# A shorter preparation: batch 0 alone, with the other statistics, the phasor and the layer 1 modulation moved into later stages

**Trace summary.** How to read it: one execution, slowest core, us unless ns; L and a number is a source line. 1 busy time by engine, 2 the same in 40 slices (tenths; PEclk the granted TensorE clock), 3 DMA queues, 4 the chain that set the end, 5 groups by cost and what they waited for, 6 DMA issues and landing times. The chain is left out here.

```text
span 2163.2 us, 26653 instructions
## 1 busy us (share of the span) xinstructions
PE 1578.9 (73%) x8736; PEld 1245.2 (58%) x8736; DVE 1306.0 (60%) x2656; ACT 831.9 (38%) x1437; POOL 639.3 (30%) x426
## 2 busy tenths in 40 slices
PE   2989898964988279999999002253099999999970
PEld 0534343423877268888888001143089999899960
DVE  6366766774666657777775658888234343434455
ACT  0575757562433144545443003021045344435320
POOL 1302020001144624444442744406611011111146
PEclk7888898986999689999999555555589999999985
DMA  6700000000011534444442330012212221222125
GB/s 215 265 1 1 1 0 0 1 1 30 1 39 39 180 132 145 145 145 145 145 145 88 89 125 0 0 40 76 87 65 89 81 79 39 81 73 87 55 80 165
DMA packets 116362, 171.85 MB, mean 79 GB/s; under 512 B 9912, under 2 KB 84024, under 8 KB 116032
## 3 DMA queue, kind: packets, MB, share of 16 engines
q1 hardware_dynamic: 104000, 137.37, 19.2%
q0 software_dynamic: 12288, 33.57, 4.9%
HBM read 108.73 MB, written 62.18 MB: 79 GB/s over the span
## 5 line engine op out<-in xcount | busy, mean ns | idle before, releaser
L2272 PE MATMUL ex_gp<-ex_hT,w_part 128*128 128x432 f32 x1152 | 251.5, 374 | 26.9 <-DVE ex_aT L2376 25.1
L2272 PEld LDWEIGHTS ex_gp<-ex_hT,w_part 128*128 128x128 f32 x1152 | 223.9, 197 | 42.9 <-DVE ex_aT L2376 31.0
L2025 POOL TENSOR_TENSOR w_part<-staging,w_part 128x2048 fp32r<-128x2048 f32 (+1 forms) x44 | 163.2, 3727 | 242.7 <-ACT w_part L2088 242.7
L2301 PE MATMUL ex_yp<-ex_aT,w_part 128*128 128x432 f32 x1152 | 231.7, 360 | 0.0
L2301 PEld LDWEIGHTS ex_yp<-ex_aT,w_part 128*128 128x128 f32 x1152 | 214.7, 188 | 9.1
L2330 ACT ACTIVATE ex_gp<-ex_gp 128x432 f32<-128x432 f32 x192 | 99.7, 519 | 298.2 <-PE ex_gp L2272 298.2
L2376 DVE TENSOR_TENSOR ex_aT<-ex_gp,ex_aT 128x432 fp32r<-128x432 f32 x192 | 114.0, 606 | 137.0 <-ACT ex_aT L2334 137.0
L2238 POOL TENSOR_TENSOR w_part<-staging,w_part 128x2048 fp32r<-128x2048 f32 x14 | 63.7, 4572 | 377.1 <-ACT w_part L2326 377.1
L1436 POOL DMA_INDIRECT slots<-dn_hall,put x128 | 134.8, 1053 | 134.8 <-DVEq L1745 97.7
L2132 DVE TENSOR_TENSOR ex_aT<-ex_a,ex_aT 128x512 fp32r<-128x512 f32 x92 | 160.0, 1740 | 2.3
L2070 PE MATMUL ex_dd<-w_part,ex_aT 128*128 128x256 f32 x1104 | 143.5, 286 | 1.5
(11 more groups left out here) (307 smaller groups left out, 3142.3 us busy)
## 6 DMA issues: line engine op xcount, KB each, us to landing
slots<-zero SPq DMA_DIRECT2D x70, 256.0 KB, 3.1
staging<-L_ffn_w SPq DMA_DIRECT2D x16, 1024.0 KB, 8.5
staging<-L_ffn_gate_w SPq DMA_DIRECT2D x23, 512.0 KB, 4.8
staging<-L_ffn_up_w SPq DMA_DIRECT2D x23, 512.0 KB, 5.9
staging<-L_ffn_down_w SPq DMA_DIRECT2D x23, 512.0 KB, 6.9
ex_rows<-slots SPq DMA_DIRECT2D x23, 512.0 KB, 3.9
y<-ex_ysb SPq DMA_DIRECT2D x23, 512.0 KB, 3.0
ex_rows<-slots SPq DMA_DIRECT2D x24, 432.0 KB
```

Source lines behind the costliest of these rows:

```text
L2025: i = pool.tensor_tensor(w_part[par][:, 1, c], staging[par][:, c], w_part[par][:, 0, c].bitcast(F32), ALU.subtract)
L2272: mm = pe.matmul(gp[f % NA][:, 0:BLK], w_part[s // NB1 % 2][:, pw, c:c + P], hT[:, ph, k, :], start=k == 0 and q == 0, stop=k == KD - 1 an ...
L2301: mm = pe.matmul(yp[j][:, 0:BLK], w[:, pw, c:c + P], aT[:, pa, k, :], start=k == 0 and q == 0, stop=k == FK - 1 and q == 2)
```

**Starting point.**

| | us |
|---|---|
| median of 3 runs | 2168.33 |
| the profiled execution: its time, its span | 2164.97, 2163.2 |
| first phasor operation starts, last ends (VectorE) | 2.43, 14.55 |
| modulation weights of both layers landed (ScalarE starts on them) | 12.35 |
| `modb` issued; median to landing (3,072 KB) | 36.30; 9.5 |
| last statistics operation in `setup` ends | 47.36 |
| first instruction of `attention` (GpSimd, SyncE) | 47.86 |
| loads of `dense_and_router`, layer 0: first issued, last (router weights) issued | 515.97, 517.97 |

**Task.**

```python
def layer(x, c, wmod, attn, ffn):                       # shortened
    mod = (silu(c) @ wmod).reshape(4, 6, 1, 256)        # c (4, 256), wmod (256, 1536)
    sa, ca, ga, sb, cb, gb = (mod[:, i] for i in range(6))
    ga, gb = [(2 * (g >= 0) - 1) * maximum(abs(g), 0.25) for g in (ga, gb)]
    x = x + ga * attn(layernorm(x) * (1 + ca) + sa)
    return x + gb * ffn(layernorm(x) * (1 + cb) + sb)
# layer 0: attn = cos/sin random-feature linear attention, 16 heads
# layer 1: attn = convolution with the powers of a complex number per column:
ph = exp(-(re**2 + im**2)) * exp(1j * arctan2(im, re))  # the "phasor"
```

**Patch.**

`setup` loads x of batch 0 first, then the layer 0 modulation weights and the attention weights, then the rest of x, the phasor's input and the router weights of both layers. It computes the layer 0 modulation and the statistics of batch 0 alone. The statistics of batches 1 to 3 stand at the start of VectorE's program in `attention`; the phasor's 62 operations are cut in five parts that stand behind steps 2, 4, 6, 8 and 9 of batch 0. The broadcast read of `modb` is issued in `attention`. GpSimd normalises batch 0 ahead of the constants instead of behind them. The layer 1 modulation, with its load of 1.5 MB, is computed in `combine`. The router weights and bias are no longer loaded in `dense_and_router`.

```diff
@@ build_program
+        rw = [sb(f"rw{l}", [P, KD, E]) for l in range(2)]
+        bias = sb("bias", [P, E])
+            env["w"] = {k: sb("at_" + k, [P, KD, D], stack=at) for k in ("wqT", "wkT", "wvT", "woT")}
@@ setup
         @block.sync
         def _(sp):
+            load_x(0)
+            load_modulation(sp, A, m, 0)
+            for k in env["w"]:
+                sp.dma_start(env["w"][k][:], A[k].rearrange("(k p) n -> p k n", p=P)).then_inc(env["w_loaded"], 16)
+            sp.wait_ge(env["x_loaded"], 16)
+            for b in range(1, BATCH):
+                load_x(b)
             sp.dma_start(env["par"][:], A["phasor"]).then_inc(env["par_loaded"], 16)
             for l in range(2):
-                sp.dma_start(ct[:, l], A[f"ct{l}"].rearrange("(k p) b -> p k b", p=P)).then_inc(loaded, 16)
-                sp.dma_start(wmod[:, l], A[f"L{l}_wmod"].rearrange("(k p) n -> p k n", p=P)).then_inc(loaded, 16)
-            sp.wait_ge(mods_ready, 1)
-            for l in range(2):
-                sp.dma_start(env["mod_rows"][l].ap(), mods[:, l].rearrange("b s d -> b (s d)")).then_inc(rows_stored, 16)
-            sp.wait_ge(rows_stored, 32)
-            sp.dma_start(env["modb"][:].rearrange("p b s d -> p (b s d)"),
...
-            sp.wait_ge(x_loaded, 64)
-            sp.wait_ge(env["mod_loaded"], 16)
+                sp.dma_start(env["rw"][l][:], A[f"rw{l}T"].rearrange("(k p) n -> p k n", p=P)).then_inc(env["rw_loaded"], 16)
+            sp.dma_start(env["bias"][:, :], A["L0_ffn_routing_bias"].rearrange("(o e) -> o e", o=1).to_broadcast([P, E])
+                         ).then_inc(env["rw_loaded"], 16)
+            store_modulation(sp, env, m, 0)
@@ setup, VectorE
             dve.memset(zero[:, :], 0.0)
-            phasor(dve, env)
...
-            dve.wait_ge(x_loaded, 64)
-            for b in range(BATCH):
-                batch_stats(dve, env, b)
+            dve.wait_ge(env["x_loaded"], 16)
+            batch_stats(dve, env, 0)
             mean_and_rstd(dve, env, 0)
+            modulation_rows(dve, m)
@@ new: the modulation of one layer
+def modulation_product(pe, m):
+    pe.wait_ge(m["silu_done"], 1)
+    for n in range(3):
+        for k in range(KD):
+            i = pe.matmul(m["ps"][:, n], m["ct"][:, k, :], m["wmod"][:, k, 512 * n:512 * n + 512],
+                          start=k == 0, stop=k == KD - 1)
+        i.then_inc(m["ps_ready"], 1)
+def modulation_rows(dve, m):
+    mods, sgn, step = m["mods"], m["sgn"], m["step"]
+    for n in range(3):
+        dve.wait_ge(m["ps_ready"], n + 1)
+        dve.tensor_copy(mods[:, 2 * n:2 * n + 2, :], m["ps"][:, n].rearrange("b (s d) -> b s d", s=2)).then_inc(step, 1)
+    dve.wait_ge(step, 3)
+    for scale in (SCALE_A, SCALE_B):
+        dve.tensor_scalar(mods[:, scale], mods[:, scale], 1.0, None, ALU.add).then_inc(m["scaled"], 1)
...
+def store_modulation(sp, env, m, layer):
+    sp.wait_ge(m["scaled"], 2)
+    sp.wait_ge(m["rows_ready"], 2)
+    sp.dma_start(env["mod_rows"][layer].ap(), m["mods"][:].rearrange("b s d -> b (s d)")).then_inc(m["rows_stored"], 16)
+    sp.wait_ge(m["rows_stored"], 16)
@@ attention, SyncE (behind the loads of rf)
-            for k in w:
-                sp.dma_start(w[k][:], A[k].rearrange("(k p) n -> p k n", p=P)).then_inc(w_loaded, 16)
+            sp.dma_start(modb[:].rearrange("p b s d -> p (b s d)"),
+                         env["mod_rows"][0].ap().rearrange("(o b) n -> o (b n)", o=1).to_broadcast([P, BATCH * 6 * D])
+                         ).then_inc(env["mod_loaded"], 16)
@@ attention, GpSimd
             pool.memset(rf[:, :], 0.0).then_inc(rf_zero, 1)
+            normal(0)
             pool.memset(headsel[:, :], 1.0).then_inc(const_step, 1)
...
-            normal(0)
             pool.wait_ge(w_loaded, 16 * (4 + HPK))
                     pool.wait_ge(hT_turned, (b + 1) * FILLS)
+                    if b == 0:
+                        pool.wait_ge(env["rstd_step"], 2 * STATS_STEPS)
                     normal(b + 1)
@@ attention, TensorE (the waits now stand ahead of the first product that needs each)
-            pe.wait_ge(rf_ready, 1)
-            pe.wait_ge(w_loaded, 16 * (4 + HPK))
-            pe.wait_ge(const_ready, 7)
@@ attention, ScalarE (the scaling of rf now stands behind the four copies of hT)
-            act.wait_ge(w_loaded, 16 * (4 + HPK))
-            act.activation(rf[:, :], rf[:, :], ACT.Copy, scale=1.0 / (2 * math.pi)).then_inc(rf_ready, 1)
-            act.wait_ge(const_ready, 7)
@@ attention, VectorE
                     distance(b, s)
+                    if first and s in PHASOR_AT:          # (2, 4, 6, 8, 9)
+                        phasor(dve, env, PHASOR_AT.index(s))
+            dve.wait_ge(env["x_loaded"], 16 * BATCH)
+            for b in range(1, BATCH):
+                batch_stats(dve, env, b)
+            mean_and_rstd(dve, env, 1)
             batch(0, True, False)
@@ dense_and_router
-                sp.dma_start(bias[:, :], A["L0_ffn_routing_bias"].rearrange("(o e) -> o e", o=1).to_broadcast([P, E])
-                             ).then_inc(w_loaded, 16)
-            sp.dma_start(rw[:], A[f"rw{layer}T"].rearrange("(k p) n -> p k n", p=P)).then_inc(w_loaded, 16)
-            pe.wait_ge(w_loaded, 16 * (1 + 4 * shared))
+            pe.wait_ge(rw_loaded, 16 * 3)
@@ combine
+        m = modulation_buffers(nc, st, 1, env["staging"][0][:].rearrange("p (k n) -> p k n", k=KD))
+            load_modulation(sp, A, m, 1)                  # SyncE
+            store_modulation(sp, env, m, 1)
+            modulation_silu(act, m)                       # ScalarE
+            modulation_columns(act, env["mod_col"], m)
+            modulation_product(pe, m)                     # TensorE
+            turn_modulation(pe, env, m, range(6))
                 if t in (4, 12):
                     coefficients(dve, env, scratch, t // 8, coef_step, n)
+                if t == 8:
+                    modulation_rows(dve, m)
```

More of the change, by code:

```diff
@@ L52 @@
 CHUNKS = -(-SEQ // CHUNK)
-PHASOR_STEPS = 62
+PHASOR_ENDS = (11, 25, 36, 54, 62)
+PHASOR_STEPS = PHASOR_ENDS[-1]
 POWER_STEPS = 140
@@ L120, in build_program @@
         mod_loaded = sem("mod_loaded")
+        rw = [sb(f"rw{l}", [P, KD, E]) for l in range(2)]
+        bias = sb("bias", [P, E])
+        x_loaded, rw_loaded = sem("x_loaded"), sem("rw_loaded")
         env = dict(locals())
-        setup(nc, A, env)
-        if stop >= 1:
-            attention(nc, A, env)
+        with ExitStack() as at:
+            env["w"] = {k: sb("at_" + k, [P, KD, D], stack=at) for k in ("wqT", "wkT", "wvT", "woT")}
+            env["w_loaded"] = at.enter_context(nc.semaphore("at_w_loaded"))
+            setup(nc, A, env)
+            if stop >= 1:
+                attention(nc, A, env)
         if stop >= 2:
-            layer_stats(nc, env, 1, [BATCH - 1])
+            layer_stats(nc, env, 2, [BATCH - 1])
             experts_of(nc, A, env, 0, then=stop >= 3)
         if stop >= 4:
-            layer_stats(nc, env, 3, [BATCH - 1])
+            layer_stats(nc, env, 4, [BATCH - 1])
             experts_of(nc, A, env, 1, out)
@@ L179, in setup @@
         sem = lambda n: st.enter_context(nc.semaphore(n))
[L180 to L185, removed]
-        env["zero_dmas"] = 0
[L187 to L192, removed]
+        x, ident, before, ones, half_pi, zero = (env[k] for k in ("x", "ident", "before", "ones", "half_pi", "zero"))
+        env["zero_dmas"] = 0
+        m = modulation_buffers(nc, st, 0)
+        const_step = sem("const_step")
         block = st.enter_context(nc.Block())
@@ L196, in _, with load_x @@
         def _(sp):
+            xin = A["L0_attn_x"].rearrange("b (t p) d -> p (b t) d", p=P)
+            def load_x(b):
+                sp.dma_start(x[:, TPB * b:TPB * (b + 1), :], xin[:, TPB * b:TPB * (b + 1), :]).then_inc(env["x_loaded"], 16)
+            load_x(0)
[5 more added lines that the diff above has]
+                load_x(b)
             sp.dma_start(env["par"][:], A["phasor"]).then_inc(env["par_loaded"], 16)
             for l in range(2):
[L199 to L213 removed]
+                sp.dma_start(env["rw"][l][:], A[f"rw{l}T"].rearrange("(k p) n -> p k n", p=P)).then_inc(env["rw_loaded"], 16)
+            sp.dma_start(env["bias"][:, :], A["L0_ffn_routing_bias"].rearrange("(o e) -> o e", o=1).to_broadcast([P, E])
+                         ).then_inc(env["rw_loaded"], 16)
+            store_modulation(sp, env, m, 0)
         @block.gpsimd
@@ L229, in _ @@
         def _(act):
[L230 to L235, removed]
+            modulation_silu(act, m)
+            modulation_columns(act, env["mod_col0"], m)
         @block.tensor
         def _(pe):
[L239 to L247, removed]
-            pe.wait_ge(const_step, 5)
[L249 to L254, removed]
+            modulation_product(pe, m)
+            pe.wait_ge(const_step, 5)
+            turn_modulation(pe, env, m, (SHIFT_A, SCALE_A))
         @block.vector
@@ L284, in _, with modulation_buffers @@
```

(176 more changed lines are left out.)

38 lines of the change are left out of this document (6 added, 32 removed).

**Forecast.** The prediction took everything before the first angle reduction at 72.21 us to be on the path, so removals there come back whole. Terms: -24 - 3 + 3 + 3 - 2 = -23 us, so 2145.5 us, range 2139 to 2153.

**Outcome.** The edit saved 0.92% of the run time.

| | before | after |
|---|---|---|
| median, us | 2168.32 (4 runs, 2163.60 to 2169.11) | 2146.95 (4 runs, 2143.05 to 2150.61) |
| ratio, 95% interval | | 0.9908 (0.9890 to 0.9927) |
| profiled execution: its time, its span | 2164.97, 2163.2 | 2150.61, 2148.9 |

The kernel became 21.4 us faster by the medians. The profiled execution of before (2164.97 us) is quicker than three of the four timed ones and that of after is the slowest of its own, so the two differ by 14.4 us only, and the traces have to be read stage by stage.

The account below looks back on a forecast made before the run.

Parts of the forecast that it names:

- The preparation was to end at 24 us instead of 47.86: Preparation: less weight data, half the modulation product (some 8 us) and shorter copies and stores end it at 24 us; gain 24 us.
- Normalising ahead of the constants: Attention opening, GpSimd: normalising batch 0 before the constants instead of after them gives 3 us more.
- The statistics of batches 1 to 3: Attention opening, VectorE: their 12 us fall into VectorE's 24.85 us of idle time and cost nothing.
- The phasor might cost 3 us in batch 0: Attention, batch 0: VectorE's idle time absorbs most of its 12 us; parts 3 to 5 stand close together, may cost 3 us.
- The layer 1 modulation was to cost 3 us in the combination: Combination: gathers set the pace, VectorE idles 32.6 us; 5.5 us of modulation rows exhaust the buffers once, about 3 us.
- Without the router weights: Start of the dense and router block: these weights held TensorE until 523.16; without them it starts 1 to 2 us earlier, either layer.

**Why the prediction was right, and where its terms were off.**

The main cause of the 21.4 us: the preparation and the opening of the attention are a serial path in front of the pipeline, and the first angle reduction moved from 72.21 to 46.74 us. Of these 25.5 us, 23.3 us are the preparation (47.86 to 24.53 us). The two traces divide them so: the modulation weights land 2.1 us earlier (10.2 instead of 12.35 us); from there to VectorE's last copy of the product it takes 8.4 instead of 13.1 us, and the modulation rows take 3.3 instead of 7.7 us, both because one layer is computed instead of two; and behind the rows 2.6 us follow instead of 14.7, because the statistics of 32 tiles, beside them the broadcast read, no longer stand there.

Putting single parts back into the changed kernel shows what each would cost in its new order, at the attention's first instruction: the layer 1 modulation 6.7 us, the phasor 3.1 us, the statistics of batches 1 to 3 9.7 us, the 3 MB broadcast read 9.3 us, and these two together 9.7 us. These prices can't be added up to the 23.3 us. The phasor above all cost nothing in the kernel before, where it was done at 14.55 us and VectorE then waited for TensorE until 16.30 us.

- **The preparation was to end at 24 us instead of 47.86.** Right: 24.53 us. The product ran 8.12 us (8 forecast) and ended at 18.6 us (17 forecast), since its weights landed at 10.2 us rather than 9; the copy, the rows, the store and the block's end behind it took 5.9 us instead of 7 and made up most of that.
- **Normalising ahead of the constants was to give 3 us more.** The mechanism was right and the size a little high: from the first attention instruction to the first angle it takes 22.2 instead of 24.3 us, 2.1 us. The normalisation starts 0.6 us behind that instruction instead of 3.2, but TensorE's first key products take 3.54 instead of 3.10 us.
- **The statistics of batches 1 to 3 were to fall into VectorE's idle time.** Right. VectorE still idles 9.79 us before the first angle, and GpSimd's normalisation beside them takes 9.65 us (9.66 before).
- **The phasor might cost 3 us in batch 0.** Too pessimistic. From the first angle on the attention takes 444.1 us with it and 443.7 us with the phasor alone put back in the preparation, and all kernels with it in the attention spread from 443.2 to 444.8. VectorE had the idle time that the profile before showed (4.59 us in step 3, 3.73 us in step 5, 6.12 us before step 10), and the parts, each a fifth of 12 us or so, fit into it.
- **The layer 1 modulation was to cost 3 us in the combination, as its rows on VectorE exhaust the four buffers once.** This term was mis-sized: it is 6.6 us in the profiled pair, and over five traces 3.8 to 10.2 us, with a mean of 6.6 (against 91.1 us without it). The rows' own stall was forecast well: one gather takes 3.95 us instead of 1.0. What the sum put at nothing is the 1.5 MB load, which holds up the first gathers (first data after 7.0 instead of 4.1 us) and by itself cost 2.2 us in the one trace that had it alone, and slips of 1.25 us each later in the block. What the forecast had wrong is that GpSimd's gathers alone set the pace and VectorE's 32.6 us of idle time are room. In the rhythm as after a stall a buffer's first gather started 3.34 us after the VectorE operation that frees it, and this loop takes 5.1 to 5.2 us per pair of tiles, against 5.0 us for its four gathers: it has hardly any slack. With the modulation back in the preparation the combination took 91.2 us and the preparation 6.7 us more. So in the stages this part of the change gained nothing: it moved its cost from one stage into another.
- **Without the router weights the block was to start 1 to 2 us earlier in either layer.** This step failed: it took TensorE's wait for the router weights as the one that holds the block. TensorE's first transposes do start earlier, 2.1 us after the block's first load instead of 7.2. But the first gate product waits for the shared weights, which ScalarE and GpSimd round and split, and ScalarE starts on them when the block's last load has landed, at 6.84 instead of 7.17 us behind the first. So that product starts only 0.3 us earlier:

```profile
532.73 2.93 PE L1511 MATMUL dn_gp<-dn_hs,w_part 128*128 128x512 f32 x6 [1.00 <-POOL w_part L1424]
```

```profile
507.23 2.93 PE L1562 MATMUL dn_gp<-dn_hs,w_part 128*128 128x512 f32 x6 [0.99 <-POOL w_part L1475]
```

The first line is of the kernel before, 16.76 us behind the block's first load (515.97), the second of the kernel after, 16.42 us behind it (490.81). In layer 1 no gain shows: from the first weight load to the last additions it took 743.6 us instead of 742.7.

The sum of the mechanisms as measured is -25.5 + 6.6 - 0.3 = -19.2 us; forecast were -23, and the medians give -21.4, with an interval from -15.8 to -23.9 us (0.9927 and 0.9890 of 2168.32). The phasor was priced 3 us too high and the combination 3.6 us too low, which offset each other; the three gains were forecast 3.3 us too high together (0.7, 0.9 and 1.7). So the terms as measured fall 3.8 us short of the forecast, and that the median came within 1.5 us of it (2146.95 against 2145.5) is in part luck within the spread of the runs.

The profiled pair differs by 14.4 us only. Its stages say where: -25.5 us before the first angle, +6.6 in the combination, +3.6 between the router's start and the experts, and 0.8 in all the rest. The 3.6 us are probably chance. That stretch took 250.6 to 251.0 us in six kernels and 254.4 and 254.7 us in two, and in these two, two of TensorE's down products took 6.2 to 6.4 instead of 4.7 to 4.9 us, in the changed kernel at a mean granted clock of 0.73 instead of 1.00. The two are the changed kernel and the one with the statistics back; those with other parts put back took 251 us with the same code in that stretch. Whole times spread more than that from run to run: on one chip the kernel before ranged from 2153.71 to 2169.01 us in 11 runs. What makes up that spread stays open.

**What to carry to other kernels.**

Work in front of a pipeline counts in full, but only for the longest of its parallel branches: from the kernel with both put back, taking out the statistics alone gained 0.4 us at the attention's start and the broadcast read alone nothing (0.8 and 1.6 us at the first angle), and both together 10 us, since each took some 10 us beside the other. Before moving work to a later stage, ask which engine bounds that stage and what couples the engines there: the attention had room for 62 small operations on VectorE at no price, while the combination, where VectorE idled 32.6 us, paid 6.6 us for 5 us of operations and a load, because the four buffers tie each gather to a VectorE operation 3.3 us before it. Idle time of an engine is room only where nothing that it releases is waited for. And where runs of one kernel spread by 15 us, read the stages in the traces and not the difference of two totals.

**What the runs showed of the hardware.**

- The first gather into a freed buffer starts 3.33 to 3.38 us after the start of the VectorE operation that frees it (0.43 us long), in 94 of 112 cases over the eight traces: in the undisturbed rhythm, where the gather before it is recorded with 1.03 us, and after a stall, where that record is 3.95 us. In 15 cases it is 4.58 to 4.66 us, one gather spacing (1.25 us) later, and in three it is less (2.0 to 3.0 us). Which of them comes is open, and so is what the 3.3 us consist of. The wait does not show as idle time of GpSimd, which stays at 3.3 to 3.7 us in the view of waits, but as a longer record of a gather before.
- A gather's data reach VectorE 1.7 to 1.9 us after the end of its record, whether the record is 0.95 or 3.95 us long (2.0 to 2.2 us at the start of the block, while the 1.5 MB load runs). The Trainium skill, Perfetto Trace Analysis, section "DMA Instruction — SWDGE (GPSIMD)", says that the recorded end of such an instruction is when the last descriptor has been written, not when the data has moved. The traces here agree.
- TensorE's granted clock takes different values for the same work: a mean of 1.00 over the 4.70 us of one down product in the kernel before and 0.73 over the 6.40 us of the same product after, with TensorE busy throughout. The stretch around them took one of two lengths, 251 or 254.6 us, in eight traces of eight kernels. The Trainium skill, TensorE: Matmul & The Clock Gate, Part 1, says that the number of products at the lower clock at a kernel's start varies from run to run of one kernel, with the phase of the activity monitor. The traces here are compatible with the same in the middle of a kernel, but none compares two executions of one kernel.
- 24 statistics operations on VectorE beside 8 normalisations on GpSimd lengthened neither: they took 7.94 us, as without company (with the statistics back in the preparation), and the normalisations 9.65 us, 9.66 without company. The 19 small operations that follow the statistics on VectorE did grow beside GpSimd, from 3.5 to 4.4 us.
